# VectorE's order in an LSTM step: half 0's second remainder ahead of half 1's products

## The diff under test

In VectorE's program for one step, `remainder2(t, 0)` and `products(t, 1)` change places. The instructions, their waits and their signals are the same.

```diff
                 gate_inputs(t, s, par, 1)
                 hidden(t, 0)
                 remainder1(t, 0)
+                remainder2(t, 0)
                 products(t, 1)
-                remainder2(t, 0)
                 cell(t, 1)
                 hidden(t, 1)
                 remainder1(t, 1)
```

## The computation

```python
def step(carry, xw_t):
    prev_h, prev_c = carry
    a = xw_t + prev_h @ Wh
    i = jax.nn.sigmoid(a[:, :Hdim])
    f = jax.nn.sigmoid(a[:, Hdim:2 * Hdim])
    o = jax.nn.sigmoid(a[:, 2 * Hdim:3 * Hdim])
    g = jnp.tanh(a[:, 3 * Hdim:])
    next_c = f * prev_c + i * g
    next_h = o * jnp.tanh(next_c)
    return ((next_h, next_c), next_h)
```

## Baseline

| | |
|---|---|
| median of 3 runs | 2503.21 us (2500.63 to 2507.8) |
| profiled execution, its own time | 2504.54 us |
| span of the profile | 2502.7 us |
| PE busy | 2344.1 us (94%) |
| PE weight loads | 2088.1 us (83%) |
| VectorE busy | 1873.9 us (75%) |
| ScalarE busy | 502.2 us (20%) |
| chain that ended last | PE 75%, DVE 20%, DMA 3%, issue 2% |
| recurrent matmuls (L541) | 49152, 273 ns each, overlapping |

### Profiler output for the unedited kernel

The page is one execution under the profiler, slowest core; times in us unless marked ns, Lnnn a source line. Parts: engine busy times, 40 slices in busy tenths (PEclk is TensorE's granted clock), DMA queues, the critical chain, the costliest instruction groups (busy, mean ns, idle before and its releaser), DMA issues.

```text
span 2502.7 us, 168705 instructions
## 1 busy us (share of the span) xinstructions
PE 2344.1 (94%) x78753; PEld 2088.1 (83%) x78753; DVE 1873.9 (75%) x8106; ACT 502.2 (20%) x2186; POOL 36.7 (1%) x20
## 2 busy tenths in 40 slices
PE   4699999999999999999999999999999999999997
PEld 2488888888888888888888888888888888888886
DVE  3267777777777777777777777777777777777776
ACT  3111221221221112212122121121221211212111
POOL 3100000000000000000000000000000000000000
PEclk8799999999999999999999999999999999999999
DMA  9900000000000000000000000000000000000000
GB/s 379 355 8 13 13 7 11 13 13 13 13 11 7 13 13 13 13 13 10 8 13 13 13 13 13 8 9 13 13 13 13 12 7 12 13 13 13 9 8 7
DMA packets 30630, 72.89 MB, mean 29 GB/s; under 512 B 10756, under 2 KB 10976, under 8 KB 28904
## 3 DMA queue, kind: packets, MB, share of 16 engines
q1 hardware_dynamic: 25176, 51.18, 6.0%
q10 hardware_dynamic: 4496, 10.65, 1.1%
q0 software_dynamic: 256, 0.26, 0.0%
HBM read 53.67 MB, written 8.39 MB: 25 GB/s over the span
## 4 chain that ended last, share of the span: by engine, by line
PE 75%; DVE 20%; DMA 3%; issue 2%; SPq 0%; ACT 0%; DVEq 0%
PE ps_rec L541 57%; PE ps_y L459 7%; PE ps_prep L459 7%; DVE xw L744 6%; DVE ps_ada L749 4%; DMA w_sb<-in_L_cond_W_dram 3%; DVE w_sb L756 3%; DVE h_sb L771 2%; DVE gates L761 2%; DVE h_sb L766 1%; DVE h_sb L775 1%; PE ps_ada L459 1%; PE ps_ada L425 1%; PE ps_ada L522 1%; PE ps_rec L459 0%
## 5 line engine op out<-in xcount | busy, mean ns | idle before, releaser
L541 PE MATMUL ps_rec<-wh_parts,h_sb 128*32 128x256 bf16 x49152 | 1448.4, 273 | 92.4 <-DVE h_sb L775 87.0
L541 PEld LDWEIGHTS ps_rec<-wh_parts,h_sb 128*32 128x32 bf16 x49152 | 1224.1, 97 | 302.4 <-DVE h_sb L775 221.0
L744 DVE STREAM_TRANSPOSE xw<-ps_rec 128x256 f32<-128x256 f32 x1024 | 469.3, 458 | 302.6 <-PE ps_rec L541 273.7
L375 ACT ACTIVATE gates<-ps_ada 128x64 f32<-128x64 f32 x1024 | 229.3, 224 | 1352.1 <-DVE ps_ada L749 1335.8
L459 PE MATMUL ps_prep<-pool_region,wx_sb 128*32 128x128 f32 x16000 | 491.2, 273 | 0.5 <-issue 0.2
L749 DVE TENSOR_REDUCE ps_ada<-xw 128x64 f32<-128x256 f32 x1024 | 435.2, 425 | 17.6
L459 PEld LDWEIGHTS ps_prep<-pool_region,wx_sb 128*32 128x32 f32 x16000 | 443.0, 110 | 3.2 <-issue 2.0
L378 ACT ACTIVATE ps_turn<-gates 128x16 f32<-128x16 f32 x1024 | 191.8, 187 | 531.1 <-DVE gates L761 531.1
L766 DVE SCALAR_TENSOR_TENSOR h_sb<-gates,ps_turn 128x16 f32<-128x16 f32 x1024 | 188.7, 184 | 129.8 <-ACT ps_turn L378 129.8
L771 DVE TENSOR_TENSOR h_sb<-h_sb 128x16 f32<-128x16 f32 x1024 | 199.7, 195 | 35.5
L775 DVE TENSOR_TENSOR h_sb<-h_sb 128x16 f32<-128x16 f32 x1024 | 192.2, 188 | 17.5
(11 more groups left out here) (104 smaller groups left out, 585.2 us busy)
## 6 DMA issues: line engine op xcount, KB each, us to landing
w_sb<-in_L_cond_W_dram SPq DMA_DIRECT2D x16, 2048.0 KB, 21.1
out_dram<-w_sb SPq DMA_DIRECT2D x256, 32.0 KB, 2.3
x_sb<-in_x_dram SPq DMA_DIRECT2D x248, 32.0 KB, 2.5
xw<-in_L_cond_Wh_dram ACTq DMA_DIRECT2D x4, 1024.0 KB, 10.3
wx_sb<-in_L_cond_Wx_dram ACTq DMA_DIRECT2D x4, 1024.0 KB, 12.4
pool_region<-in_L_cond_W_dram SPq DMA_DIRECT2D x1, 1024.0 KB, 6.0
wx_sb<-in_L_cond_base_up_dram ACTq DMA_DIRECT2D x1, 1024.0 KB, 17.8
down_sb<-in_L_cond_base_down_dram ACTq DMA_DIRECT2D x1, 1024.0 KB, 13.9
```

The lines of the kernel that those rows point to most:

```text
L375: nc.scalar.activation(gates[nh][:, 0:GATES * HG], inputs[nh], ACT.Tanh, scale=0.5).then_inc(gates_done[nh], 1)
L541: last = nc_mm(ps_rec[nh][GROUP * j:GROUP * j + GROUP, 0:GATES * HU], h_bits[:, c, :, 1], rhs[:, :, u0:u0 + HU], start=(first and w == 0), ...
L744: nc.vector.transpose(xw[par][:, nh, :, :, s:s + LEAD], ps_rec[nh][:, 0:GATES * HU]).then_inc(turn_done[nh], 1)
```

## On the chip

Run time went up by 3.2%.

The changed kernel took 2582.52 us, median of 4 runs (2579.77 to 2587.57), against 2502.26 us before (4 runs): a ratio of 1.0315, 95% interval 1.03 to 1.0331. That is 80.3 us slower; 2595 was forecast.

A forecast was written before the change was run, and what follows sets the result against it. The prediction took each of 512 steps to be bound by the TensorE-VectorE loop, with TensorE waiting for half 1's state. A delay of 0.18 us a step, 92 us in all, added to 2503 gave 2595 us, between 2570 and 2610.

The forecast's parts named there:

- half 1 has no slack: In each recurrence step, TensorE already waits for half 1's state, ready at 1304.01 us, so any delay of it lengthens the step.
- this costs 0.18 us a step: Half 1's cell update moves from 1302.94 to about 1303.12 us, and everything dependent behind it moves by the same 0.18 us.
- The 92 us of the sum: Whole recurrence: half 1's delay of 0.18 us in each of 512 steps adds 92 us to 2503.
- TensorE already waits 0.12 us for half 1: Mid-step on TensorE: weight loads end at 1303.95 and resume at 1304.07 us, read as a 0.12 us wait for half 1.
- The rival reading: The 0.12 us gap is machine turnover and half 0's start sets the loop: 0.04 us off each step, 2483 us; faster 0.03.
- the products issue 0.11 us behind the remainder: VectorE's queue: half 1's products no longer start at 1302.71 us but 0.11 us behind half 0's second remainder, at about 1302.90.
- the gain for half 0: Half 0's second remainder could start 0.04 us earlier, only letting TensorE begin its 36 products sooner and wait longer behind them.

## Review

### Why the prediction was right in direction and size, and where its reading was wrong

The main cause: the change makes VectorE stand still in front of half 1. Half 0's second remainder needs the result of the first, and half 1's products, which used to run in that pause, now wait behind it. Half 1's state comes some 0.18 us later in a step, TensorE already waits for it, and so a step grows from 4.59 to 4.76 us. With everything in the changed place but the dependence taken away (the remainder then works out the first one again), the kernel took 2524.29 us instead of 2582.52: 58 of the 80 us are the stall, or 63 of 83 by the time of the recurrence alone. The other 20 or so are one short instruction's place in the queue; with one more independent instruction ahead of the products, and nothing moved, it took 2520.5 us against 2501.05 before.

**That half 1 has no slack, so that its delay goes into the step: right.** From the cell update of half 1 on, the delay passed through tanh, hidden state, remainders and the last 60 products to the next transpose. That it is TensorE's wait which makes it cost was shown by giving TensorE 48 products ahead of that wait instead of 36. VectorE's order then lost half 1 nearly as much (1.42 us instead of 1.26 behind half 0's first remainder), and yet the changed order was the faster one, 2586.0 us against 2601.13.

**That this costs 0.18 us a step: slightly too large.** The cell update moved from 0.38 to 0.56 us behind half 0's first remainder, as summed; but that first remainder lay 0.01 us earlier, and over the whole recurrence the growth was 82.6 us, 0.16 a step. Where the last 0.01 goes is not traced. The 92 us of the sum became 80.3 timed. This is the term that was mis-sized, by an eighth.

**That TensorE already waits 0.12 us for half 1: wrong in size, 0.03 us.** The 0.12 was the gap in the weight loads. Behind the gap eight loads came in 0.12 us, twice their usual rate: the loads run ahead of the products and catch up. Against a step without any wait they ended only 0.03 us later. So half 0 has nearly no slack either: with its second remainder moved behind half 1's cell, which delays half 0 by 0.20 us and half 1 not at all, the kernel took 2592.43 us, 91 more; an expectation built on 0.12 us of slack had said 2550. The rival reading, that the gap is the engine's own turnover and half 0's start sets the step, would have made the kernel faster (2483 us). It was wrong too: with half 0 delayed the loads run on without a gap. But it was right that half 0 is close to setting the step. The forecast survived, since it needed only that half 1's slack be no more than nothing, and that was so. The section "Tensor Engine Instruction (MATMUL, LD_WEIGHTS)" of the page "Perfetto Trace Analysis" in the Trainium skill says that TensorE's queue can pull weight loads ahead of products in flight; the eight loads in 0.12 us, against four in 0.11 elsewhere, agree.

**That the products issue 0.11 us behind the remainder, and the remainder waits for the first one: right.** They started 0.11 us behind it, and it 0.24 us behind the first one. A VectorE instruction of 16 columns shows 0.17 to 0.21 us here, but an independent one starts 0.10 to 0.11 us behind it; one that needs its result waits for its end and 0.03 to 0.04 us more, 0.22 to 0.24 in all. In the Trainium skill the page "VectorE: DVE Perf Modes", section "The DRAIN you can't avoid", says of a chain of copies that a semaphore after each costs nothing extra. For these short instructions the measurement differs: a wait on the result of the instruction just ahead makes 0.24 us of 0.11, and it was worth 58 us here.

**That the gain for half 0 is worth nothing: right.** It came to 0.03 us a step (0.24 instead of 0.27), and TensorE, starting sooner, waited longer for half 1. Where half 0 does set the step, with 48 products ahead of the wait, a like gain (0.22 instead of 0.27) gave 15.1 us.

**What the prediction did not name:** it put the whole shift down to where the products stand and did not split it. It also missed that the products of half 1 wait for ScalarE's tanh at their old place, so 0.04 us of queue stood empty there, and the products move by 0.06 us and not 0.11 behind an extra instruction; measured, it cost 0.04 us a step.

### What to carry to other kernels

Between two dependent short VectorE instructions there is room for one independent instruction, and here it held back the second of them by only 0.03 us; take it out and the queue stands still for all that comes behind. Where two chains feed an engine that waits for both, price both delays: bringing one forward gains nothing while the other sets the step. And judge an engine's wait not by the gap in its weight loads, but by how much later the same load ends than in a step without the wait.

### What was not expected of the hardware

- Weight loads after a gap came eight in 0.12 us, against four in 0.11 us in a steady stream, so a gap of 0.12 us in the loads cost 0.03 us. The products behind it started 0.12 us after those ahead of it, where 0.11 is usual.
- An added VectorE instruction that shows 0.18 us in every one of 512 steps cost 0.04 us a step, 19.5 us in all.
- Two transposes that lay 0.98 us apart while the second waited for TensorE lay 0.82 to 0.84 us apart when it did not; in one step the second started at 1341.67 us, while the reduction ahead of it, from 1341.33 for 0.43 us, still showed as running.
- The recurrence began at 133.3 us in one profile and at 140.3 us in another, with the same setup; the granted clock of the first 140 us was 0.90 and 0.82. The difference of two spans can be off by that much.
